# Four fp8 staging tiles, edge-placed output-projection steps, constants loaded in two groups, and the last value projections moved into the first attention chunk

## What was changed

- The ternary tiles are staged in four fp8 tiles instead of two, so a conversion waits for the store of the tile four back instead of two back. The tile layout in on-chip memory is moved to make room.
- Four of the projection's value jobs are affected: of the last chunk's rows (row tiles 12 to 15) all eight halves of the value projection leave the first stage, and are computed in the first attention chunk, nine products per pair of heads, three after each group of scores, into the bank that the output projection uses later. VectorE copies them out instead of ScalarE. Row tile 11's value job is put among the last chunk's Q and K jobs.
- The output projection's nine steps per pair: three now stand at the first group of a pair and six over the groups after it; before, the nine stood from the third group on.
- The weight mean: 76 tiles instead of 64 are reduced by the end of attention (44 instead of 28 of them on VectorE during attention), and 20 instead of 32 on ScalarE during the MLP.
- The small constants are loaded in two groups: identity and columns behind the first row tile, the other three behind the fourth. TensorE and ScalarE start after the first group.
- The first transpose of the last stage is issued in the middle of the MLP's last row tile, and its copy on ScalarE ahead of the wait for that tile's end. Some positions of the attention's tail move by one to three places.

```diff
...
     s_xqc = sb("c_xqc", [128, DM], BF16, stC)
+    s_wq82 = sb("c_wq82", [128, 1024], F8, stC)
...
     s_wst.append(sb("c_wst2", [128, 1024], F32, stC))
+    sb("c_pad2", [128, 8 * 512], BF16, stC)
+    s_wq8 += [s_wq82, sb("c_wq83", [128, 1024], F8, stC)]
...
-    k_ld = sem("k_ld"); dv = Tick(sem("dve_chain"))
+    k_ld = sem("k_ld"); k2_ld = sem("k2_ld"); dv = Tick(sem("dve_chain"))
...
     wo_ld = sem("wo_ld"); qt_ld = [sem(f"qt_ld{i}") for i in range(8)]
-    b_st = sem("b_st"); b_exp = sem("b_exp"); b_mk = sem("b_mk")
+    b_st = sem("b_st"); b_exp = sem("b_exp"); b_mk = sem("b_mk"); v_full = sem("v_full"); v_ev = sem("v_ev")
...
     q_ld = [sem(f"q_ld{i}") for i in range(3)]; q_1 = sem("q_1"); q_3 = sem("q_3")
-    q_st = [sem(f"q_st{i}") for i in range(2)]
+    q_st = [sem(f"q_st{i}") for i in range(4)]
...
             for _i in range(4):
-                a_jobs += [_u[2 * _i], _q[_i], _u[2 * _i + 1]]
+                a_jobs += [_u[2 * _i]] + ([_q[_i]] if _c == 1 or _i < 3 else []) + [_u[2 * _i + 1]]
         else:
-            a_jobs += _u[0:2] + _q[0:1] + _u[2:4] + _q[1:2] + _u[4:8] + _q[2:4]
+            a_jobs += _u[0:3] + [("v", 2, 3)] + _u[3:8]
...
             a_order.append(("lnA", _t + 2))
-    WM_A = 36
+    WM_A = 32
...
-    _w = iter(range(WM_A, 64))
-    wm_pairs = {_p: [next(_w) for _ in range(1 if _p < 24 else 2)] for _p in range(8, 30)}
+    WM_B = 76
+    _w = iter(range(WM_A, WM_B))
+    wm_pairs = {_p: [next(_w) for _ in range(1 if _p < 16 else 2)]
+                for _p in range(4, 32)}
...
         i, size = n - b_first[8 * c + hp], 4 * c + 3
-        if c == 0 or not 2 <= i <= size - 2:
+        if c == 0 or i > size - 2:
             return range(0)
-        lo, hi = (-(-(j - 2) * 9 // (size - 3)) for j in (i, i + 1))
+        lo, hi = (3 + -(-(j - 1) * 6 // (size - 2)) if j else 0 for j in (i, i + 1))
         return range(9 * (8 * c + hp - 8) + lo, 9 * (8 * c + hp - 8) + hi)
+    def v_steps(n):
+        c, hp, kt = b_groups[n]
+        i = n - b_first[hp]
+        return range(9 * hp + 3 * i, 9 * hp + 3 * i + 3) if c == 0 else range(0)
...
-    tail_x = {3: 11, 8: 12, 11: 13, 14: 14, 17: 15}
-    tail_out = {4: 24, 5: 25, 6: 26, 7: 27, 9: 28, 10: 29, 12: 30, 13: 31}
+    tail_x = {4: 11, 9: 12, 12: 13, 16: 14, 20: 15}
+    tail_out = {4: 24, 5: 25, 7: 26, 8: 27, 10: 28, 11: 29, 13: 30, 14: 31}
...
                 c_order += [("wq", next(_w)) for _ in range(2)]
-            if _t == 6:
+            if _t == 5:
...
-        pe.wait_ge(k_ld, 16 * 5)
+        pe.wait_ge(k_ld, 16 * 2)
...
             pe.wait_ge(a_sq, n + 1)
+            if n == 0:
+                pe.wait_ge(k2_ld, 16 * 3)
...
-        for i in range(4):
-            pe.wait_ge(hj_rel[i], 24)
...
                 pe.wait_ge(b_exp, n - 1)
+            else:
+                for i in range(2 * n, 2 * n + 2):
+                    pe.wait_ge(hj_rel[i], 22)
...
+        def b_v(step):
+            q, i = step // 9, step % 9
+            qs, h2 = q // 2, q % 2
+            if i == 0:
+                pe.wait_ge(a_nmx, 4)
+                if q:
+                    pe.wait_ge(v_ev, q)
+                pe.matmul(p_mi[:], s_one3[:], s_bv[:, h2 * 512:(h2 + 1) * 512], start=True, stop=False,
+                          skip_group_check=True)
+                return
+            k = i - 1
+            w0 = 16384 + h2 * 4096 + k * 512
+            mm = pe.matmul(p_mi[:], s_xnt[1][:, k * 512 + qs * 128:k * 512 + (qs + 1) * 128],
+                           s_wqkv[:, w0:w0 + 512], start=False, stop=(k == 7), skip_group_check=True)
+            if k == 7:
+                mm.then_inc(v_full, 1)
...
                     pe.wait_ge(wo_ld, 16)
-                    pe.wait_ge(a_bias, 4)
+                    pe.wait_ge(v_ev, 8)
...
             transpose8(p_tb, s_xn2).then_inc(tb_full, 1)
+        def d_bank(use):
+            m = d_no[use]
+            if m >= 2:
+                pe.wait_ge(d_tc, m - 1)
+            return p_trd[m % 2]
+        def d_trx(t):
+            pe.wait_ge(dq_ld[t % 2], 16 * (t // 2 + 1))
+            transpose8(d_bank(("x", t)), s_xq[t % 2]).then_inc(d_tp, 1)
...
                 b_turn_x((pair - 11) // 2)
+            for step in v_steps(n):
+                b_v(step)
...
                 for ic in range(NIC):
+                    if t == 15 and ic == 16:
+                        d_trx(0)
...
+        def b_v_out(q):
+            t, h2 = 12 + q // 2, q % 2
+            v.wait_ge(v_full, q + 1)
+            dst = s_kv[:].rearrange("p (h n) -> p h n", h=8)[
+                :, 4 * h2:4 * h2 + 4, S + t * 130:S + (t + 1) * 130].rearrange("p h (s d) -> p h s d", d=65)
+            src = p_mi[:].rearrange("p (h s d) -> p h s d", s=2, d=64)
+            for side in range(2):
+                dv.inc(v.tensor_copy(dst[:, :, side, 0:64], src[:, :, side, :]))
+            v.wait_ge(dv.sem, dv.n)
+            v.drain().then_inc(v_ev, 1)
...
                 b_evac(pair - 8)
+            else:
+                b_v_out(pair)
...
         def wd_partial():
-            v.wait_ge(wd_red, 32)
+            v.wait_ge(wd_red, 20)
...
             chained(v.tensor_scalar(ws[:], ws[:], MAGIC - 1.0, MAGIC + 1.0, ALU.max, ALU.min))
-            if n >= 2:
-                v.wait_ge(q_st[n % 2], 16 * (n // 2))
-            v.tensor_scalar(s_wq8[n % 2][:], ws[:], MAGIC, None, ALU.subtract,
+            if n >= 4:
+                v.wait_ge(q_st[n % 4], 16 * (n // 4))
+            v.tensor_scalar(s_wq8[n % 4][:], ws[:], MAGIC, None, ALU.subtract,
...
         a.activation(s_sq[0][:, 0:1], s_onesf[:, 0:1], AF.Identity)
-        a.wait_ge(k_ld, 16 * 5)
+        a.wait_ge(k_ld, 16 * 2)
...
                 a.wait_ge(wd_red, j - 1)
-            a.dma_start(out=s_wmc[j % 2][:], in_=wtile(2, j)).then_inc(wd_ld[j % 2], 16)
+            a.dma_start(out=s_wmc[j % 2][:], in_=wtile(2, 12 + j)).then_inc(wd_ld[j % 2], 16)
...
             a.activation(s_wmc[j % 2][:], s_wmc[j % 2][:], AF.Abs,
-                         accum_out=s_wac[:, 64 + j:65 + j]).then_inc(wd_red, 1)
-            if j + 2 < 32:
+                         accum_out=s_wac[:, WM_B + j:WM_B + 1 + j]).then_inc(wd_red, 1)
+            if j + 2 < 20:
...
                              bias=s_b1c[:, ic:ic + 1]).then_inc(c_gel, 1)
-                if c == 1 and ic % 2:
-                    wd_tile(16 + ic // 2)
+                if c == 1 and ic % 3 == 2:
+                    wd_tile(10 + ic // 3)
...
                 wd_load(1)
-                for j in range(16):
+                for j in range(10):
...
         a.wait_ge(c_w1, 128)
-        for i in range(2):
-            a.wait_ge(q_st[i], 16 * 48)
+        for i in range(4):
+            a.wait_ge(q_st[i], 16 * 24)
...
                         in_=scr_w8[1][:, ks].bitcast(BF16)).then_inc(u8_ld[k // 4], 16)
+        def d_ev(use, dst):
+            m = d_no[use]
+            a.wait_ge(d_tp, m + 1)
+            a.activation(dst, p_trd[m % 2][:], AF.Copy).then_inc(d_tc, 1)
+        def d_evx(t):
+            if t >= 2:
+                a.wait_ge(d_u, 8 * (t - 1))
+            d_ev(("x", t), s_xqt[t % 2][:])
+        d_evx(0)
...
-        for t in range(4):
+        a_load_x(0)
+        for dst, src in ((s_ident, ident_in), (s_cols, cols_in)):
+            sp.dma_start(out=dst[:], in_=src).then_inc(k_ld, 16)
+        for t in range(1, 4):
             a_load_x(t)
-        for dst, src in ((s_ident, ident_in), (s_cols, cols_in), (s_ind, ind_in), (s_identf, identf_in),
-                         (s_mask, mask_in)):
-            sp.dma_start(out=dst[:], in_=src).then_inc(k_ld, 16)
+        for dst, src in ((s_ind, ind_in), (s_identf, identf_in), (s_mask, mask_in)):
+            sp.dma_start(out=dst[:], in_=src).then_inc(k2_ld, 16)
...
         for i in range(4):
-            sp.wait_ge(hj_rel[i], 24)
+            sp.wait_ge(hj_rel[i], 22)
...
             for j in wm_pairs.get(pair, ()):
-                if j + 2 < 64:
+                if j + 2 < WM_B:
...
-        sp.wait_ge(wm_red, 64)
+        sp.wait_ge(wm_red, WM_B)
...
-        for i in range(4):
-            g.wait_ge(hj_rel[i], 24)
...
             if pair in (3, 6, 9, 11, 13, 15):
+                if pair == 3:
+                    for i in range(4):
+                        g.wait_ge(hj_rel[i], 22)
+                elif pair == 13:
+                    g.wait_ge(v_ev, 8)
...
                 g.dma_start(out=scr_w8[i // 32][:, (i % 32) * 1024:(i % 32 + 1) * 1024],
-                            in_=s_wq8[i % 2][:]).then_inc(q_st[i % 2], 16)
+                            in_=s_wq8[i % 4][:]).then_inc(q_st[i % 4], 16)
...
```

More of the change, by code:

```diff
@@ L146, in build_program @@
     stA = ExitStack()
+    s_xta = [sb(f"a_xt{i}", [128, DM], F32, stA) for i in range(2)]
     s_xnt = [sb(f"a_xnt{i}", [128, 8 * 512], BF16, stA) for i in range(2)]
-    s_xta = [sb(f"a_xt{i}", [128, DM], F32, stA) for i in range(2)]
     s_xn = [sb(f"a_xn{i}", [128, DM], BF16, stA) for i in range(2)]
@@ L681, in pe_prog @@
```

(14 more changed lines are left out.)

## The program it belongs to

```python
def _L0_attn_ref(x, ...):                       # x: [8, 2048, 1024], 16 heads of 64
    qkv = (_layer_norm(x, ln1_g, ln1_b) @ Wqkv + bqkv)
    q, k, v = ...                               # RoPE on q and k
    scores = jnp.einsum('bhqd,bhkd->bhqk', q, k) / math.sqrt(hd)
    scores = jnp.where(causal[None, None], -jnp.inf, scores)
    attn_out = jnp.einsum('bhqk,bhkd->bhqd', softmax(scores), v)
    x = x + (attn_out @ Wo + bo)
    h = _layer_norm(x, ln2_g, ln2_b)
    return x + gelu(h @ W1 + b1) @ W2 + b2      # W1: 1024x4096, W2: 4096x1024

def _L0_ffn_ref(x, w_gate, w_up, w_down):       # 4096x1024, 4096x1024, 1024x4096
    # _weight_quant: ternary weights, scale from mean(|w|) of the whole matrix
    # _act_quant: 8-bit activations, scale from max(|x|) of each row
    gate = silu(_bitlinear(x, w_gate))
    return _bitlinear(gate * _bitlinear(x, w_up), w_down)

x = _layernorm(x + _L0_attn_ref(x, ...))
x = _layernorm(x + _L0_ffn_ref(x, ...))
```

## Where the time went without the edit

| | |
| --- | --- |
| measured time, median of 3 runs | 1844.15 us (1840.43 to 1850.4) |
| profiled execution, its own time | 1837.64 us |
| span of its slowest core | 1836.1 us (cores: 1812.8 to 1836.1) |
| TensorE matmul busy | 1674.7 us, 91% |
| VectorE busy | 1027.5 us, 56% |
| ScalarE busy | 718.5 us, 39% |
| GpSimd busy | 226.0 us, 12% |
| mean granted TensorE clock of that core | 0.959 |

### Profiler output for the unedited kernel

How to read it: one execution, slowest core, us unless ns; L and a number is a source line. 1 busy time by engine, 2 the same in 40 slices (tenths; PEclk the granted TensorE clock), 3 DMA queues, 4 the chain that set the end, 5 groups by cost and what they waited for, 6 DMA issues and landing times.

```text
span 1836.1 us, 29948 instructions; the slowest of 8 cores (1812.8 to 1836.1 us)
## 1 busy us (share of the span) xinstructions
PE 1674.7 (91%) x10156; PEld 793.6 (43%) x10156; DVE 1027.5 (56%) x1670; ACT 718.5 (39%) x956; POOL 226.0 (12%) x339
## 2 busy tenths in 40 slices
PE   4789988888888997987999999999999999999997
PEld 2344443344444443433444444444444444444443
DVE  6567744655443666757767765444444444444443
ACT  3356667788998232450220401222222222222221
POOL 2000024322121111111111210000000000000000
PEclk9899977899999998998999999999999999999999
DMA  9758686643476579886575677000000000000100
GB/s 193 184 160 248 207 196 149 165 138 116 119 169 145 154 222 314 288 275 206 177 224 183 205 237 270 7 29 29 29 29 29 29 30 29 29 29 29 41 24 35
DMA packets 82166, 246.73 MB, mean 134 GB/s; under 512 B 10713, under 2 KB 27225, under 8 KB 79074
## 3 DMA queue, kind: packets, MB, share of 16 engines
q1 hardware_dynamic: 60146, 156.72, 27.4%
q0 software_dynamic: 14384, 58.73, 12.6%
q10 hardware_dynamic: 7488, 29.36, 4.7%
HBM read 216.44 MB, written 53.50 MB: 147 GB/s over the span
## 4 chain that ended last, share of the span: by engine, by line
PE 60%; DMA 16%; DVE 14%; issue 6%; ACT 1%; SPq 1%; POOL 1%; DVEq 1%; ACTq 0%; POOLq 0%
PE p_g L706 12%; PE p_u L706 12%; PE p_d L719 12%; DMA scr_w<-c_wq 8%; PE p_mlp L673 5%; PE p_h L607 3%; PE p_ac L542 3%; PE p_st L515 3%; PE p_hj L449 3%; PE p_trd L423 2%; PE p_mi L567 2%; PE p_hj L467 2%; DMA b_qt<-scr_q 2%; DMA a_wst<-wut 2%; DMA a_xt<-x 2%
## 5 line engine op out<-in xcount | busy, mean ns | idle before, releaser
L1162 ACT ACTIVATE b_pt<-p_st,a_bneg 128x1024 bf16<-128x1024 f32 (+1 forms) x288 | 289.0, 1071 | 51.4 <-PE p_st L515 48.5
L1038 DVE SCALAR_TENSOR_TENSOR d_h<-p_u,g_dcu,d_sg 128x512 f32<-128x512 f32 x128 | 95.9, 750 | 324.7 <-PE p_u L706 323.9
L706 PE MATMUL p_g<-d_wg,d_xqt 128*128 128x512 fp8e4 x1024 | 242.7, 380 | 4.4 <-ACT d_xqt L1227 4.4
L706 PE MATMUL p_u<-d_wu,d_xqt 128*128 128x512 fp8e4 x1024 | 242.8, 380 | 0.0
L719 PE MATMUL p_d<-d_wd,d_hqt 128*128 128x512 fp8e4 x1024 | 231.1, 379 | 0.9 <-ACT d_hqt L1227 0.9
L607 PE MATMUL p_h<-c_xn2t,c_w1b 128*128 128x512 bf16 x1024 | 226.8, 381 | 5.4 <-ACT c_h1t L1194 5.4
L673 PE MATMUL p_mlp<-c_w2b,c_h1t 128*128 128x512 bf16 x1024 | 229.2, 385 | 1.1 <-ACT c_h1t L1194 1.1
L1248 ACT ACTIVATE d_sg<-p_g,g_dcg 128x512 f32<-128x512 f32 x128 | 88.0, 687 | 310.5 <-PE p_g L706 310.5
L1194 ACT ACTIVATE c_h1t<-p_h,c_cols 128x512 bf16<-128x512 f32 x128 | 86.4, 686 | 270.1 <-PE p_h L607 266.0
L673 PEld LDWEIGHTS p_mlp<-c_w2b,c_h1t 128*128 128x128 bf16 x1024 | 101.7, 99 | 127.1 <-issue 10.1
L542 PE MATMUL p_ac<-a_KV,b_pt 128*128 128x65 bf16 x2176 | 130.2, 203 | 27.8 <-DVE b_an L873 19.7
(11 more groups left out here) (141 smaller groups left out, 1683.9 us busy)
## 6 DMA issues: line engine op xcount, KB each, us to landing
a_wst<-wgt SPq DMA_DIRECT2D x32, 512.0 KB, 5.0
a_wst<-wut SPq DMA_DIRECT2D x32, 512.0 KB, 5.3
c_wst<-wgt SPq DMA_DIRECT2D x32, 512.0 KB, 6.4
c_wmc<-wdt ACTq DMA_DIRECT2D x32, 512.0 KB, 7.1
c_wst<-wut SPq DMA_DIRECT2D x32, 512.0 KB, 5.3
c_wst<-wdt SPq DMA_DIRECT2D x32, 512.0 KB, 4.4
scr_w<-c_wq POOLq DMA_DIRECT2D x96, 128.0 KB, 5.0
b_xt<-x SPq DMA_DIRECT2D x16, 512.0 KB, 4.4
```

Source lines behind the costliest of these rows:

```text
L706: mm = pe.matmul(p[n % 2][:], s_xqt[t % 2][:, k * 128:(k + 1) * 128], w8[:, k * INNER + oc * 512:k * INNER + (oc + 1) * 512], start=(k == ...
L1038: v.scalar_tensor_tensor(h[:, oc * 512:(oc + 1) * 512], p_u[n % 2][:], s_dcu[:, t:t + 1], s_sg[n % 2][:], ALU.mult, ALU.mult).then_inc(d_h, 1)
L1162: a.activation(s_pt[n % 4][:].rearrange("p (s q) -> p s q", s=2)[:, :, lo:512], p_st[n % 2][:].rearrange("p (s q) -> p s q", s=2)[:, :, lo ...
```

## Expected

TensorE was taken as the bottleneck of every stage, its matmuls busy for 91% of the span. The terms 26 + 3 + 10 + 4 + 3.5 = 46.5 us off 1844 gave 1798 us, range 1778 to 1824 us.

## On the chip

The edit saved 2.6% of the run time.

The changed kernel is faster by 2.6%: the ratio to the kernel before is 0.9741, with a 95% interval of 0.970 to 0.9781. With 1846.68 us before, that is 1799 us, and the two executions behind the ratio took 1794.82 and 1800.24 us. In some executions of every kernel here the cores of one die ran at a lower granted clock; the ratios leave these out (the plain median of the changed kernel, 1827.32 us, has two of them in four), and on the chip of the last three experiments they were so many that the intervals are wide and the stage lengths of the profiled execution are used instead. The two profiled executions differ by less than the ratio says: 1837.64 us, shorter than the four of the kernel before that are behind the ratio (1840.43 to 1850.4 us), and 1800.24 us, so 37.4 us.

What follows compares the result with a forecast made beforehand.

Steps and rivals of the forecast that it cites:

- The staging tiles: MLP: four tiles nearly end VectorE's 74.4 us of store waits, and with them TensorE's 25.9 us wait; 26 us.
- Fewer weight tiles in the MLP and the moved tail steps: MLP and attention's tail: fewer weight-mean tiles and moved tail steps together bring 3 us.
- The value products: Attention's first chunk: 72 products moved from the first stage fill gaps and may keep the clock up; 10 us net.
- the chunk takes hardly longer than now: Attention's first chunk: if dense products keep the clock up, the added value products hardly lengthen it.
- The steps at a pair's start: Attention: they cover part of TensorE's 19.7 us wait for normalisation; 4 us, since ScalarE's exponentials limit later chunks.
- The early transpose: Start of the last stage: removes 3 to 3.5 us between 1118.74 and 1122.42.
- The earlier constants: Constants loaded earlier bring 1 us at most.
- The other side: Clock stays 0.50, moved products cost 31 us, normalisations come 15 us later, loads replace stores: 1855 us; slower 0.02.

Runs made afterwards that it cites:

- the last three experiments: Changed kernel, output-projection steps back from the third group: 0.9886; kernel before, four staging tiles alone: 0.9975; changed kernel, weight means split as before: 0.9819.

## Review

### Why the prediction was right in its time and where its steps failed

**The time.** 1798 us were predicted; the ratio gives 1799 us. That the number is so close is luck: two terms that were too large and one that came to nothing were made up for by one that was too small, and the profiled executions of the two kernels differ by only 37.4 us, where the sum had 46.5 us and the ratio has 48 us.

**The main cause of the gain** is in two places of about equal size. Placing three of the nine output-projection steps at the first group of each attention pair is worth 17 to 19 us: with this alone put back to its old place, attention grew from 333.9 to 352.8 us in the mean of the cores and the mean core from 1790.4 to 1807.6 us (first to last instruction), while moving the value products back left the later chunks as short as they had become. The other is the stretch from the first MLP product to the end of the MLP, which fell from 514.1 to 491.2 us, 22.9 us. It needs the four staging tiles: with two of them and all else changed, that stretch took 517.0 us and the kernel 1827.06 us.

These two and the 1 to 2 us of the value products come to more than the 36.4 us of the mean core. With the value products put back, the first stage took 256.2 us, and in the kernel before with 72 unused products added to attention, which leaves that stage alone, 258.2 us, against 252.1 us for the same products in the kernel before. So most of the difference is one between executions and not of the change.

**The staging tiles: right in kind, but TensorE's wait did not go.** The step said that with VectorE's 52 waits for the stores of the fp8 tiles, TensorE's 25.9 us of waiting for the evacuations would go. The stores' waits went, but TensorE still waits 19.7 us, 17.3 us of it in one piece in the first MLP chunk. There VectorE has 13 tiles to convert between the end of the tail's work and the first evacuation, and now waits for their loads, up to 3.59 us each. Core 1 of the changed kernel:

```profile
649.87 2.11 DVE L966 TENSOR_SCALAR b_xs<-p_tb,c_cols 128x128 bf16<-128x128 bf16 x8 [5.75 <-DMA scr_xt<-b_xs]
...
695.43 0.76 DVE L1022 TENSOR_SCALAR c_wst<-c_wst,g_wcol 128x1024 f32<-128x1024 f32 x1 [3.59 <-DMA c_wst<-wgt]
...
697.77 1.22 DVE L1033 TENSOR_TENSOR c_x<-c_x,p_mlp 128x1024 f32<-128x1024 f32 x1
```

From the end of the tail's work at 652.0 us to the first evacuation are 45.8 us, against 50.7 us on the same core before; TensorE, whose tail is 7.6 us shorter, comes to the second product earlier and waits for VectorE again. Only in the later chunks did the waits shrink as forecast: on core 7 that for the evacuations of the second chunk went from 10.5 to 3.3 us. In the kernel before, four tiles alone did take nearly all of the wait away, from 23.6 to 6.1 us in the mean of the cores, but shortened the MLP by only 13.8 us. Taken out of the changed kernel they cost 25.6 us. So the size of this term depends on what else is changed; for the whole stretch 26 + 3 us were predicted and 22.9 us measured. The Trainium skill, "Perfetto Trace Analysis", section "Optimization Strategy", reads gaps that repeat on an engine that should be busy as a possible sign of too few buffers. VectorE's 52 waits for stores, 74.4 us in all, fit that, and the traces add that the next resource, the three load tiles, stood close behind.

**What the prediction left too small beside it.** Fewer weight tiles in the MLP and the moved tail steps were put at 3 us. The tail fell by 7.6 us. TensorE's wait of 6.0 us for VectorE's normalised rows is gone from it, and since the tail stayed at 74 to 75 us with the projection's steps, the value products, the staging tiles or the split of the weight tiles put back, the moved tail steps are what is left as its cause; no run puts them back alone. With the old split of the weight tiles the MLP took 11.8 us more. But with two staging tiles both were worth nothing, because VectorE then sets the end of this stretch.

**The value products: the clock was right, the sum was wrong.** The prediction had the clock stay up in attention's first chunk, filled with value products, and it did: 1.00 instead of 0.50. The activity is the cause, since 72 products added to the kernel before, 15.5 us of work, brought the clock from 0.50 to between 0.94 and 1.00 and the kernel's time only to a ratio of 1.0015. The Trainium skill, "TensorE: Matmul & The Clock Gate", Part 1, says the same, that activity releases the throttle. The failed step is "the chunk takes hardly longer than now". It takes 48.5 instead of 37.2 us, and with the 72 unused products it took 40.4 us: the value halves share one result bank, and TensorE waits 6.3 us for the copies out of it, most of the remaining 8.1 us. The first stage gave back some 10 us as forecast (245.4 against 256.2 us on one chip, in kernels with the products moved and moved back). Ten us net were predicted; with the products moved back the stage sum grew by 2.2 us and the kernel took 1800.04 us.

**The steps at a pair's start: mis-sized, 4 us predicted, 17 to 19 us measured.** The price was taken from TensorE's waits for the normalisation, 19.7 us, cut down because ScalarE limits the later chunks. These waits did fall by 4.6 us (17.5 to 12.9 us in the mean of the cores), but they were not what the steps were worth. ScalarE's limit was not tight: at one border of two pairs in the third chunk, ScalarE itself stood idle 0.58 us, since the old steps ran between that wait and the next scores, and over that chunk its idle time fell from 12.0 to 3.8 us. A pair at the full clock fell from 11.70 to 11.21 us, 3.9 us for eight pairs, which is about half of the 8.2 us that the chunk gained. The other part was not in the sum at all: with the gaps closed, the granted clock from 400 to 450 us is 1.00 instead of 0.94 on core 7.

**The early transpose: 3 to 3.5 us predicted, nothing measured.** The gap in front of the last stage fell from 4.1 to 0.2 us, but the stage itself grew from 702.3 to 707.1 us. The failed step took TensorE's gap for the whole price. VectorE needs 10.2 us from the MLP's last row tile to the first result of the last stage that it takes over, in both kernels, and this sets the pace there: TensorE, started earlier, filled its result banks, waited 4.36 us and went on with slower products.

**The earlier constants** were put at 1 us at most, outside the sum; TensorE's first product starts 1.2 us earlier.

**The other side** did not come: the clock did not stay at 0.50, and TensorE's waits for the normalisation, which VectorE's extra weight tiles were to lengthen, fell. Loads did replace stores as VectorE's wait, but cost less: 28.0 us in the mean of the cores, where the stores had cost 71.3 us.

### What to carry to other kernels

Price a filler by what stands behind the gap. As far as this kernel shows, if the gap also delays the inputs of the engine that sets the pace, or lets TensorE's clock fall, it is worth more than the wait that the trace names; if the filler needs a shared bank or an engine that is still busy, it is worth less. When a wait for stores is removed, look at the loads of the same loop: here they were the next to bind. Before a gap of one engine is closed, look whether the engine that takes its results would be ready any sooner; here it was not. And test changes on one engine's chain together: here the smaller improvements of the MLP stretch were worth nothing with two staging tiles and about 9 us more with four (22.9 us against 13.8 us for the tiles alone).

### What was not expected of the hardware

Adding 15.5 us of TensorE products to a stretch at the 1.2 GHz level cost only 3 us of it (37.2 to 40.4 us), because the clock went to the 2.4 GHz level. Gaps well under 1 us at the borders of pairs (0.45 and 0.34 us) went with a mean clock of 0.94 over 50 us, and closing most of them went with 1.00. On core 7 of the kernel before, the clock stayed at 1.00 for the first 24 us of these and fell to 0.50 at about 434 us, after 14 us in which TensorE was never idle for more than 0.45 us at a time. With nothing but the place of the output projection's steps put back, the clock was 0.93 again.
